# Layer 3's last group turned back in quarters before its normalisation, and another order of layer 0's steps, in a four-layer graph network

### What does this kernel compute?

```python
x = _layernorm(x + _L0_gnn_ref(adj, x, L0_gnn_attn), axis=-1)     # softmax(leaky_relu(s_i + s_j) masked by adj) @ x
x = _layernorm(x + _L1_gnn_ref(x, adj), axis=-1)                  # max over neighbours, 0 where there are none
x = _layernorm(x + _L2_gnn_ref(x, adj), axis=-1)                  # the same
x = _layernorm(x + _L3_gnn_ref(x, adj, L3_gnn_W, L3_gnn_a), axis=-1)   # attention over h = x @ W

def _layernorm(x, axis=-1, eps=1e-05):
    m = jnp.mean(x, axis=axis, keepdims=True)
    v = jnp.var(x, axis=axis, keepdims=True)
    return (x - m) / jnp.sqrt(v + eps)
```

### What was edited?

Layer 3, group 3: its totals are turned back to natural order before they are normalised. The 64 matmuls go in four quarters of two row tiles, each into a bank of its own; VectorE takes the moments of a quarter from PSUM, ScalarE its root, VectorE scales it into `ranked`, and each quarter has an output transfer of its own. The 0/1 matrices of group 0 are made before the first scores of layer 3, and those of group 3 in group 1's turn instead of group 2's. Layer 1: from group 1 on, `unpack` comes ahead of the own rows on TensorE. Layer 0: the order tables differ; among others group 0's normalisation, group 1's sums (`weigh1` on TensorE) and its split come after the last tile.

```diff
-DVE_AFTER = {3: ["half_decode0"], 7: ["rest_decode0", "classes0"], 8: ["rank0"], 9: ["index0", "lone_a0"], 10: ["turn0"], 11: ["lone_b0"], 12: ["pack0"], 13: ["join_rows0"], 14: ["lone_d0"],
-             15: ["decode1", "classes1"], 16: ["rank1"], 17: ["index1", "lone_a1"], 18: ["lone_b1", "score0"], 19: ["weigh0"], 20: ["pack1"],
-             21: ["split0"], 22: ["splitb0", "lone_d1"],
-             23: ["decode2", "classes2"], 24: ["rank2"], 25: ["index2", "lone_a2", "nat0", "norm0"], 26: ["lone_b2", "turn1", "score1"],
-             27: ["weigh1"], 28: ["pack2", "half_decode3", "split1"], 29: ["splitb1"], 30: ["lone_d2"],
-             31: ["rest_decode3", "classes3", "rank3", "index3", "lone_a3", "score2", "pack3", "lone_b3", "weigh2", "nat1", "turn2",
-                  "split2", "splitb2", "lone_d3", "norm1", "turn3", "score3", "weigh3", "nat2",
-                  "late_score3", "late_weigh3", "split3", "splitb3", "late_split3", "late_splitb3", "norm2", "norm3"]}
-PE_AFTER = {9: ["places0"], 10: ["permute0"], 11: ["lone_a0"], 12: ["packs0"], 13: ["lone_c0"],
-            17: ["places1"], 18: ["permute1"], 19: ["lone_a1", "score0"], 20: ["packs1"], 21: ["weigh0"], 22: ["lone_c1"],
-            24: ["back_a0", "back_b0"], 25: ["places2"], 26: ["permute2"], 27: ["lone_a2", "score1"], 28: ["packs2", "weigh1"], 29: ["lone_c2"],
-            31: ["back_a1", "places3", "permute3", "packs3", "score2", "lone_a3", "back_b1", "weigh2", "lone_c3", "back_a2", "score3", "back_b2",
-                 "weigh3", "late_weigh3", "back_a3", "back_b3", "late_back3"]}
-ACT_AFTER = {14: ["lone_b0"], 21: ["lone_b1", "score0"], 23: ["split0"], 28: ["norm0"], 29: ["lone_b2", "score1"],
-             31: ["split1", "score2", "lone_b3", "split2", "norm1", "score3", "late_score3", "split3", "late_split3", "norm2", "norm3"]}
+DVE_AFTER = {7: ["half_decode0", "rest_decode0", "classes0"], 8: ["rank0"], 9: ["index0"], 13: ["pack0", "lone_a0", "join_rows0"], 
+             14: ["lone_b0"], 15: ["decode1"], 16: ["classes1", "rank1", "turn0"], 17: ["lone_d0", "index1"], 18: ["lone_a1"], 
+             19: ["lone_b1"], 20: ["score0"], 22: ["weigh0"], 23: ["pack1", "decode2", "classes2", "rank2", "split0"], 24: ["splitb0"], 
+             25: ["index2"], 26: ["lone_d1", "lone_a2", "lone_b2", "pack2"], 27: ["half_decode3", "score1", "nat0"], 28: ["turn1"], 
+             29: ["weigh1"], 31: ["norm0", "rest_decode3", "split1", "classes3", "rank3", "splitb1", "index3", "lone_d2", "lone_a3", "score2",
+                  "lone_b3", "weigh2", "pack3", "turn2", "split2", "nat1", "splitb2", "norm1", "lone_d3", "score3", "weigh3", "late_score3", "turn3",
+                  "late_weigh3", "split3", "nat2", "splitb3", "late_split3", "norm2", "late_splitb3", "norm3"]}
+PE_AFTER = {9: ["places0"], 10: ["permute0"], 11: ["packs0"], 13: ["lone_a0"], 16: ["places1"], 17: ["lone_c0", "permute1"], 19: ["packs1", "lone_a1"], 
+            21: ["score0"], 23: ["weigh0"], 25: ["places2", "lone_c1", "permute2"], 26: ["back_a0", "lone_a2"], 27: ["packs2", "back_b0", "score1"], 
+            31: ["weigh1", "lone_c2", "places3", "permute3", "back_a1", "score2", "packs3", "lone_a3", "back_b1", "weigh2", "lone_c3", "back_a2",
+                 "score3", "back_b2", "weigh3", "late_weigh3", "back_a3", "back_b3", "late_back3"]}
+ACT_AFTER = {17: ["lone_b0"], 22: ["score0"], 25: ["lone_b1"], 27: ["split0", "lone_b2"], 29: ["score1"], 31: ["norm0", "split1", "score2",
+                  "lone_b3", "split2", "norm1", "score3", "late_score3", "split3", "late_split3", "norm2", "norm3"]}
...
+TURNS_MADE = [0, 3, 1]
...
+        ps_last = [banks[2], banks[3], banks[5], banks[7]]
...
-                for i, g in enumerate(TURNED):
+                for i, g in enumerate(TURNED[:-1]):
                     for j in range(HALVES):
                         t0 = g * GT + j * HT
-                        if g == G - 1 and j:
-                            sp.wait_ge(last_home_copied, 1)
-                        else:
-                            sp.wait_ge(home_copied, i * HALVES + j + 1)
+                        sp.wait_ge(home_copied, i * HALVES + j + 1)
                         sp.dma_start(out_rows[:, t0:t0 + HT, :], ranked[:, t0:t0 + HT, 0:F]).then_inc(out_written, 16)
-                sp.wait_ge(out_written, 16 * len(TURNED) * HALVES)
+                for q in range(QUARTERS):
+                    t0 = (G - 1) * GT + q * QT
+                    sp.wait_ge(last_normed, q + 1)
+                    sp.dma_start(out_rows[:, t0:t0 + QT, :], ranked[:, t0:t0 + QT, 0:F]).then_inc(out_written, 16)
+                sp.wait_ge(out_written, 16 * ((len(TURNED) - 1) * HALVES + QUARTERS))
...
-                    normalise(3, g, 0, CUT, GT)
-                    root(3, g, 1, 0, CUT)
+                    if g < G - 1:
+                        normalise(3, g, 0, CUT, GT)
+                        root(3, g, 1, 0, CUT)
                     if 0 < g < G - 1:
                         bring_home(g - 1)
-                bring_home(2)
+                for q in range(QUARTERS):
+                    act.wait_ge(variance_ready, norms(3, G - 1, 0) + q + 1)
+                    nc.scalar.activation(deviation[:, q * QT:(q + 1) * QT], variance[:, q * QT:(q + 1) * QT], ACT.Sqrt).then_inc(deviation_ready, 1)
...
+                    if g:
+                        unpack(1, g)
                     pe.wait_ge(sel32_made, g + 1)
                     if g:
                         pe.wait_ge(own_read, g * HALVES)
@@ -1057,7 +1066,8 @@
                         for t in range(GT):
                             last = mm(ps_own(c)[:, 0, :], sel32[:, t, ORDER[c] * P:(ORDER[c] + 1) * P], ranked[:, g * GT + t, 0:F], start=(t == 0), stop=(t == GT - 1))
                     last.then_inc(own_made, 1)
-                    unpack(1, g)
+                    if g == 0:
+                        unpack(1, g)
...
-                    pe.wait_ge(turn3_made, i + 1)
+                    pe.wait_ge(turn3_made, TURNS_MADE.index(g) + 1)
...
-                    if g == 1:
+                    if g == 0:
                         bring_home(0, range(HALVES), 0, GT)
                 sums(2 * G + 1, W3)
-                bring_home(2, range(HALVES), CUT, GT)
-                bring_home(2, range(HALVES), 0, CUT)
+                pe.wait_ge(turn3_made, len(TURNED))
+                pe.wait_ge(home_copied, (len(TURNED) - 1) * HALVES)
+                pe.wait_ge(totals_read, LAST_EARLY + 1)
+                for q in range(QUARTERS):
+                    ts = range(q * QT, (q + 1) * QT)
+                    for c in range(GT - 1, -1, -1):
+                        if q == 0 and c == CUT - 1:
+                            pe.wait_ge(totals_read, LAST_EARLY + 2)
+                        for i, t in enumerate(ts):
+                            last = mm(ps_last[q][:, i * F:(i + 1) * F], turn3(G - 1, t // HT)[:, c, (t % HT) * P:(t % HT + 1) * P],
+                                      record[:, (G - 1) * GT + c, 0:F], start=(c == GT - 1 and i == 0), stop=(c == 0 and i == QT - 1))
+                    last.then_inc(last_home, 1)
...
+                turn_rows3(0)
                 for g in range(G):
                     b = G + 1 + g
                     scores(b, W3)
@@ -1655,18 +1676,36 @@
                     if g == G - 1:
                         scores(b + 1, W3)
                         weigh(b + 1, W3)
-                    if g == 2:
+                    if g == 1:
                         turn_rows3(G - 1)
                     add_totals(b)
-                    normalise(3, g, 0, CUT, GT)
                     if g == G - 1:
                         add_totals(b + 1)
-                    normalise(3, g, 1, 0, CUT)
-                    if g < 2:
+                    else:
+                        normalise(3, g, 0, CUT, GT)
+                        normalise(3, g, 1, 0, CUT)
+                    if g == 1:
                         turn_rows3(g)
-                t0 = (G - 1) * GT + HT
-                dve.wait_ge(home, len(TURNED) * HALVES)
-                V.tensor_copy(ranked[:, t0:t0 + HT, 0:F], ps_nat[1][:, :].rearrange("p (t f) -> p t f", t=HT)).then_inc(last_home_copied, 1)
+                dve.wait_ge(normed_act, act_norms(3, G - 2))
+                for q in range(QUARTERS):
+                    ts = range(q * QT, (q + 1) * QT)
+                    qs = slice(q * QT, (q + 1) * QT)
+                    n = norms(3, G - 1, 0) + q
+                    dve.wait_ge(last_home, q + 1)
+                    for i, t in enumerate(ts):
+                        do(V.bn_stats(moments[:, t, :], ps_last[q][:, i * F:(i + 1) * F]))
+                    after()
+                    for t in ts:
+                        do(V.bn_aggr(mean_var[:, t, :], moments[:, t, :]))
+                    after()
+                    V.tensor_scalar_add(variance[:, qs], mean_var[:, qs, 1], EPS).then_inc(variance_ready, 1)
+                    dve.wait_ge(deviation_ready, n + 1)
```

(13 more changed lines are left out.)

### What does the profiler show before the change?

How to read it: one execution, slowest core, us unless ns; L and a number is a source line. 1 busy time by engine, 2 the same in 40 slices (tenths; PEclk the granted TensorE clock), 3 DMA queues, 4 the chain that set the end, 5 groups by cost and what they waited for, 6 DMA issues and landing times.

```text
span 927.1 us, 10404 instructions
## 1 busy us (share of the span) xinstructions
PE 442.1 (48%) x3660; PEld 374.8 (40%) x3660; DVE 494.0 (53%) x1707; ACT 245.3 (26%) x379; POOL 566.8 (61%) x648
## 2 busy tenths in 40 slices
PE   1547759849596744071716022222216013286557
PEld 0213428618596744071716022222215013286447
DVE  5647496796875644848393324344352025362670
ACT  5757666553022400101010102020202024334030
POOL 4203777477375057777776477777773777777740
PEclk9778889969797957595859555555557557597877
DMA  9999999972123022323232112222221222232210
GB/s 358 428 415 421 397 390 400 321 237 51 25 49 64 24 58 54 74 55 75 54 75 49 48 53 74 54 75 54 74 54 47 52 55 53 54 77 54 55 55 25
DMA packets 36471, 117.96 MB, mean 127 GB/s; under 512 B 10424, under 2 KB 22464, under 8 KB 32064
## 3 DMA queue, kind: packets, MB, share of 16 engines
q1 hardware_dynamic: 17664, 79.29, 21.7%
q0 software_dynamic: 18176, 37.76, 17.7%
q10 hardware_dynamic: 576, 0.20, 0.1%
HBM read 106.61 MB, written 10.60 MB: 126 GB/s over the span
## 4 chain that ended last, share of the span: by engine, by line
POOL 34%; PE 21%; DVE 20%; issue 15%; DMA 7%; ACT 2%; POOLq 0%; ACTq 0%; DVEq 0%
POOL big L657 21%; POOL work L657 13%; PE bank L1058 5%; DVE sel_mem L1543 3%; PE bank L960 3%; PE bank L996 3%; DMA work<-in_adj_dram 3%; PE bank L879 3%; PE bank L1097 2%; PE bank L1026 2%; DVE work L1553 1%; DMA big<-table,index 1%; DVE moments L1484 1%; DVE sel_mem L1354 1%; DVE sel_mem L1266 1%
## 5 line engine op out<-in xcount | busy, mean ns | idle before, releaser
L657 POOL DMA_INDIRECT big<-table,index x305 | 295.4, 968 | 179.3 <-issue 91.4
L657 POOL DMA_INDIRECT work<-table,index x239 | 229.7, 961 | 86.2 <-issue 72.5
L743 ACT ACTIVATE work<-work 128x4096 bf16<-128x4096 uint32 x32 | 115.7, 3615 | 68.0 <-DMA work<-in_adj_dram 39.8
L1058 PE MATMUL bank<-ranked,sel_mem 128*128 128x128 f32 x512 | 66.5, 299 | 97.9 <-DVE sel_mem L1543 97.9
L1058 PEld LDWEIGHTS bank<-ranked,sel_mem 128*128 128x128 f32 x512 | 65.7, 214 | 99.0 <-DVE sel_mem L1543 99.0
L728 ACT ACTIVATE deviation<-variance 128x6 f32<-128x6 f32 (+2 forms) x32 | 6.5, 203 | 375.0 <-DVE variance L1489 374.9
L879 PE MATMUL bank<-work,fold_w 128*128 128x512 bf16 x256 | 78.2, 461 | 0.0
L938 PE MATMUL bank<-dst_parts,shifts_bf 128*128 128x3 bf16 x96 | 3.8, 168 | 121.6 <-DVE dst_parts L1185 121.6
L1553 DVE TENSOR_REDUCE big<-big 128x128 f32<-128x256 f32 (+5 forms) x28 | 31.1, 1111 | 53.8 <-DMA big<-table,index 53.3
L1553 DVE TENSOR_REDUCE work<-work 128x128 f32<-128x256 f32 (+5 forms) x28 | 31.0, 1108 | 46.2 <-DMA work<-table,index 45.7
L938 PEld LDWEIGHTS bank<-dst_parts,shifts_bf 128*128 128x128 bf16 x96 | 3.2, 105 | 122.8 <-DVE dst_parts L1185 82.3
(11 more groups left out here) (257 smaller groups left out, 995.1 us busy)
## 6 DMA issues: line engine op xcount, KB each, us to landing
work<-in_adj_dram SPq DMA_DIRECT2D x32, 2048.0 KB, 13.6
big<-table,index POOLq DMA_INDIRECT x305, 2.6
work<-table,index POOLq DMA_INDIRECT x239, 2.5
table<-record SPq DMA_DIRECT2D x1, 2112.0 KB, 16.7
table<-ranked SPq DMA_DIRECT2D x8, 258.0 KB, 4.5
sel_mem<-in_x_dram SPq DMA_DIRECT2D x1, 2048.0 KB, 9.2
table<-work SPq DMA_DIRECT2D x4, 390.0 KB, 2.5
table<-record SPq DMA_DIRECT2D x4, 384.0 KB, 2.8
```

The costliest lines, as they stand in the source:

```text
L657: pool.indirect_dma_start(out=got[:, slot, :], out_offset=None, in_=table, in_offset=bass.IndirectOffsetOnAxis(ap=ap, axis=0)).then_inc(la ...
L743: nc.scalar.activation(mask_buf[t % 2], adj_buf[t % 3].bitcast(U32), ACT.Copy, accum_out=row_sum[:, t:t + 1]).then_inc(masked, 1)
L1058: last = mm(ps_own(c)[:, 0, :], sel32[:, t, ORDER[c] * P:(ORDER[c] + 1) * P], ranked[:, g * GT + t, 0:F], start=(t == 0), stop=(t == GT - 1))
```

### How long did it take before?

| | |
|---|---|
| time, median of 3 runs | 933.01 us (930.79 to 934.98) |
| profiled execution, its own time | 929.19 us |
| its span, first to last instruction | 927.1 us |
| busy: GpSimd / VectorE / TensorE / ScalarE | 61% / 53% / 48% / 26% |
| chain that ended last, by engine | GpSimd 34%, TensorE 21%, VectorE 20%, issue 15%, DMA 7% |
| gathers (line 657) | 544, some 0.96 us each |
| mean granted TensorE clock | 0.728 |

### Faster or slower?

New time over old: 0.9718, so faster.

The kernel takes 906.03 us (median of 4 runs, 904.1 to 907.75) beside 931.9 us for the kernel before in the same comparison; the ratio is 0.9718 (95% interval 0.968 to 0.9755), so 26.3 us (22.8 to 29.8) are gone. By that ratio the time is 905.6 us, just under the range of 906 to 924 that was forecast; the median itself lies just inside its lower end. The profiled execution is the slowest of the four, 907.75 us with a span of 906.0, so the two traces differ by 21.1 us, less than the medians.

What follows compares the result with a forecast made beforehand. Three stages were each taken as bound by a chain of its own. Layer 3 gives 5.5 + 4.5 - 2 = 8 us, layers 1 and 0 give 5 each: 933 - 8 - 5 - 5 = 915 us, 8 times in 10 between 906 and 924.

Steps and rivals of the forecast that it cites:

- Layer 0: the load ends 15 us sooner: Layer 0: deferring steps ends the load some 15 us earlier, but they delay group 3's index; 5 us gained, very uncertain.
- Layer 1: with the unpacking ahead, merging runs beside the own rows: Layer 1: unpacking ahead of the own rows lets merging run beside them; the gathers then bind, 5 us less.
- Layer 3: making group 3's matrices held VectorE: Layer 3's end: matrices made in group 1's turn free VectorE about 5.5 us earlier; then group 3's gathers landing limits.
- Layer 3: the normalisation leaves the path ahead of the turning back: Layer 3's end: moments, root and scaling ahead of the turning back go; TensorE starts it some 4.5 us earlier.
- keeps its 17.28 us: Layer 3's last turning back: it starts earlier on TensorE but its length stays 17.28 us.
- Behind the last quarter some 2 us come on top: Layer 3's end: about 2.5 us of moments, root and scaling replace a 0.7 us copy; 2 us subtracted from the gain.
- The rival story: Layer 0: late group 0 return and deferred steps end it 20 us later, giving 940 us; slower overall given 0.04.

### Why was the prediction right in its direction and short in its size?

The prediction, 915 us from 8 us in layer 3, 5 in layer 1 and 5 in layer 0, named the right stages. The kernel came to 906.03 us, 26.3 us faster by the ratio 0.9718 where 18 were forecast, because layer 3 gave more than was reckoned (12.1 us alone, 9.7 to 14.4, where 8 were forecast), and layer 1 somewhat more (7.6 for 5; 5.9 in the traces). Layer 0 gave 5.4 us for 5.

The main cause of the outcome is that waits in three stages were taken off the path that sets the end, and that they add up. In layer 0 GpSimd had stood idle for 13.7 us until group 3's index was made; in layer 1 the unpacking had stood behind 16.19 us of own rows; in layer 3 group 2's totals had stood behind 10.6 us of matrices, and the turning back behind 4.75 us of waiting for the normalisation. Measured one by one: with layer 0's order alone the kernel was 5.4 us faster, with layer 1's unpacking moved alone 7.6 us, with layer 3's part alone 12.1 us, together 25.1.

- *Layer 0: the load ends 15 us sooner, GpSimd is done with group 2's gathers at 235 us, and the deferred steps then hold up group 3's index, so 5 us are left.* The first part is right: the last search ended 15.5 us sooner (216.7 for 232.2 us). The size is right by luck. Group 3's gathers started 5.1 us sooner, and the order alone gave 5.4 us (interval 3.4 to 7.3), but their index was there at 238.1 us and held up nothing. GpSimd did: it was free of group 2 at 242 us, not at 235, since these gathers waited until 195.28 us for group 0's return to end. Which of the moved steps made the load end sooner wasn't tried.
- *Layer 1: with the unpacking ahead, merging runs beside the own rows, and the gathers bind; 5 us.* Right in mechanism. The last merge now starts at the landing of the last gather, and the stage is 5.8 to 5.9 us shorter in the traces; with only the unpacking moved the kernel was 7.6 us (5.0 to 10.2) faster.
- *Layer 3: making group 3's matrices held VectorE when group 2's sums were ready; 5.5 us go, then the landing of group 3's gathers is the limit.* Right in size: with the matrices moved alone the kernel was 6.0 us faster (4.1 to 7.8). Wrong in what limits next: VectorE then waits 5.0 us for TensorE's sums of group 2, and no gather stands on the chain from there to the end.
- *Layer 3: the normalisation leaves the path ahead of the turning back, some 4.5 us.* Right: its 4.75 us of idle TensorE are 0 now.
- *The turning back "keeps its 17.28 us" on TensorE.* This step failed, and it is the largest miss of the sum: 3.0 us. The turning back took 14.31 us. What shows the reason: in the kernel before, with matmuls that nobody reads put into the 4.75 us of waiting, and nothing else changed, it took 14.53 us and the kernel was 3.1 us faster (0.7 to 5.4). The 17.28 us had been the price of the idle time: the granted clock behind it was 0.50 for 4.4 us and 0.82 in the next 4.0, and it was 1.00 from the start where TensorE had not paused. So by the traces taking that wait away gave about 7.7 us and not 4.75. The Trainium skill, "TensorE: Matmul & The Clock Gate", section "What's actually happening", says that "the default state is throttled, and activity releases the throttle"; the trace agrees, with 20 matmul records in 4.4 us at 0.50 and 38 in 4.0 us at 1.00.
- *Behind the last quarter some 2 us come on top, for moments, root and scaling in place of a copy.* This term was mis-sized too: it cost 0.3 us, so 1.7 us of the miss are here. The work is there, 2.4 us from 900.62 to 903.0, beside 0.69 us of copy. But from VectorE's last result to the end of the span it is 3.0 us, where it was 4.4; the last output transfer carries two row tiles instead of four. The whole stretch behind TensorE grew by 0.3 us, 5.40 us for 5.14. That the smaller transfer is the reason was only read from the traces, not tried.

The rival story, that the deferred steps would hold up group 3's index and group 0's late return group 2's gathers by 20 us, had its condition come true in part. Group 2's gathers did wait for that return: GpSimd stood idle for 17.9 us, 13.1 of them after group 2's index was there at 182.2 us, and started 7.7 us later than before, at 195.28 for 187.63. But group 3's index came 9.3 us sooner than before, since the load had ended 15.5 us sooner, and GpSimd went on to group 3 without a pause. Had the return not been late, group 3's index at 238.1 us would have been the next limit, some 4 us sooner still; that is an estimate from these rows, and was not tried.

The profiled execution of the change shows only 1.6 us gained in layer 0, and two short idle times of TensorE ahead of that layer's last matmuls looked like the reason. Making group 3's turning matrix earlier moved the idle time without removing it, and the time stayed (922.23 us beside 923.41 for the order alone, both with intervals of some 2 us to either side). The execution of the change ended layer 0 some 4.5 us later than that of the order alone; 1.9 us of this are a longer last turning back, 12.76 us for 10.89, which began at a granted clock of 0.50 instead of 1.00. Why the clock differed there, after idle times of 2.0 us ahead of the last sums in both, and where the other 2.6 us come from, stays open.

### What carries over to other kernels?

A wait of TensorE ahead of a burst of matmuls can cost more than its length, here 4.75 us of waiting and 3.0 us of slower matmuls behind it: look at the granted clock behind it, and count what the burst would take at 1.00. A normalisation that works row by row can follow a reordering of rows, so it may move behind the matmuls that reorder them, cut into pieces that hide under the rest. And ask of every engine's order which step stands ahead of a result that waits for it without needing it: here, tried one by one, another order was worth 5.4 us in layer 0, 7.6 in layer 1 and 6.0 in layer 3, while the busy time of each engine changed by less than 1%.

### What was unexpected of the hardware?

Twenty useless matmuls made the kernel 3.1 us faster (0.9967, 0.9942 to 0.9992). After a 4.75 us pause in the kernel before, the granted clock was still low for several microseconds of dense matmuls: 0.50 from 904.6 to 909.0 us, 0.82 from 909.0 to 913.0, while a pause of 0.29 us between the added matmuls and the turning back left it at 1.00. A matmul of 128x128 in f32 (two records) takes about 0.22 us at a granted clock of 1.00, 14.31 us for 64; at 0.50 it is about twice that, 20 records in 4.4 us.
